# Attention of a fused transformer layer: wider PSUM reads, masked queries by DMA, and an order of its own for each engine

**Trace summary.** The page is one execution under the profiler, slowest core; times in us unless marked ns, Lnnn a source line. Parts: engine busy times, 40 slices in busy tenths (PEclk is TensorE's granted clock), DMA queues, the critical chain, the costliest instruction groups (busy, mean ns, idle before and its releaser), DMA issues. The chain is left out here.

```text
span 683.6 us, 23842 instructions
## 1 busy us (share of the span) xinstructions
PE 601.4 (88%) x8665; PEld 500.9 (73%) x8665; DVE 490.6 (72%) x1461; ACT 342.1 (50%) x870; POOL 287.2 (42%) x375
## 2 busy tenths in 40 slices
PE   1999998998995999999999588988989899889995
PEld 0787786887875899999999476766766676667773
DVE  3484565465575677777777566888888888878896
ACT  4538548548544444444444334555555555555542
POOL 2055064074072830000000303567666766666664
PEclk9999999999998899999999756999999999999997
DMA  9025535446156344445554502432443244323120
GB/s 306 34 106 200 198 138 204 164 152 217 74 199 234 113 129 154 152 150 152 156 164 128 156 23 67 131 95 66 144 142 95 66 157 130 95 66 95 34 66 32
DMA packets 62230, 88.60 MB, mean 130 GB/s; under 512 B 8532, under 2 KB 48436, under 8 KB 62132
## 3 DMA queue, kind: packets, MB, share of 16 engines
q1 hardware_dynamic: 52340, 66.61, 29.3%
q0 software_dynamic: 7520, 20.07, 9.3%
q10 hardware_dynamic: 2272, 0.53, 0.4%
HBM read 46.94 MB, written 40.24 MB: 128 GB/s over the span
## 5 line engine op out<-in xcount | busy, mean ns | idle before, releaser
L1703 POOL DMA_INDIRECT yg<-d_grouped_y,from_row x64 | 63.7, 996 | 15.5 <-issue 11.6
L986 ACT ACTIVATE silu<-e_up 128x176 f32<-128x176 f32 x72 | 22.9, 318 | 91.0 <-PE e_up L91 91.0
L89 PE MATMUL e_up<-wb,xb 128*128 x144 | 51.0, 354 | 1.5 <-DVE xb L1009 1.5
L1639 DVE TENSOR_TENSOR probs<-a_ring,causal_s 128x256 f32<-128x256 f32 x128 | 45.2, 414 | 9.3 <-PE a_ring L1400 8.9
L1545 ACT ACTIVATE hid<-a_ring,b 64x128 f32<-64x128 f32 x32 | 11.6, 363 | 79.0 <-PE a_ring L1428 75.8
L1528 ACT ACTIVATE with_mem<-a_ring 128x340 f32<-128x340 f32 x128 | 46.8, 447 | 4.5 <-PE a_ring L1381 4.5
L91 PE MATMUL e_up<-wb,xb 128*128 x144 | 46.9, 326 | 0.0
L90 PE MATMUL e_up<-wb,xb 128*128 x144 | 46.8, 325 | 0.0
L833 POOL TENSOR_TENSOR ticks<-lane 128x1 f32<-128x1 f32 x4 | 2.2, 561 | 97.7 <-DVE slot_i L746 97.7
L1418 PE MATMUL a_ring<-wo,attT 128*128 128x256 f32 x128 | 37.3, 416 | 6.5 <-ACT attT L1537 3.2
L1023 DVE TENSOR_TENSOR h_sb<-e_up,silu 128x128 f32<-128x128 f32 x72 | 21.0, 292 | 29.8 <-ACT silu L986 23.0
(11 more groups left out here) (290 smaller groups left out, 2064.6 us busy)
## 6 DMA issues: line engine op xcount, KB each, us to landing
v<-d_rows SPq DMA_DIRECT2D x77, 128.0 KB, 2.0
d_grouped_y<-y_sb SPq DMA_DIRECT2D x73, 128.0 KB, 1.9
d_v<-v_half SPq DMA_DIRECT2D x8, 544.0 KB
d_q<-halves SPq DMA_DIRECT2D x8, 512.0 KB
d_k<-halves SPq DMA_DIRECT2D x8, 512.0 KB
total<-d_base SPq DMA_DIRECT2D x8, 512.0 KB
out<-total SPq DMA_DIRECT2D x7, 512.0 KB, 3.9
v<-d_v SPq DMA_DIRECT2D x6, 544.0 KB
```

The costliest lines, as they stand in the source:

```text
L89: pe.matmul(out, a[0], b[0], start=start, stop=False)
L1639: dve.tensor_tensor(probs[:, j, :, :], ps[:, 0:4 * CH].rearrange("p (h i) -> p h i", i=CH), causal[:, :].unsqueeze(1).broadcast_to([P, 4, ...
L1703: pool.indirect_dma_start(yg[tile % GATHERS][:, k, :], None, d["grouped_y"], bass.IndirectOffsetOnAxis(ap=c["from"][:, k, tile:tile + 1], ...
```

**Timings so far.**

| | before |
|---|---|
| time, median of 3 runs | 671.49 us |
| profiled execution, span | 683.6 us |
| TensorE matmul busy | 601.4 us (88%), 8665 instructions |
| TensorE weight load busy | 500.9 us (73%) |
| VectorE busy | 490.6 us (72%), 1461 instructions |
| ScalarE busy | 342.1 us (50%), 870 instructions |
| GpSimd busy | 287.2 us (42%), 375 instructions |
| DMA moved | 88.60 MB |

**Computes.**

```python
def causal_linear_attention(q, k, v, chunk=128):
    ...
    def step(carry, xs):
        S, z = carry
        qc, kc, vcc = xs
        scores = jnp.einsum('bhid,bhjd->bhij', qc, kc) * mask
        num = jnp.einsum('bhij,bhje->bhie', scores, vcc) + jnp.einsum('bhid,bhde->bhie', qc, S)
        den = scores.sum(-1) + jnp.einsum('bhid,bhd->bhi', qc, z)
        out = num / jnp.clip(den, EPS)[..., None]
        S = S + jnp.einsum('bhjd,bhje->bhde', kc, vcc)
        z = z + kc.sum(2)
        return ((S, z), out)
...
        a_c = jnp.einsum('bhsd,hde->bhse', sq, M)
        n_c = jnp.clip(jnp.einsum('bhsd,hd->bhs', sq, z), EPS)[..., None]
        out_coarse = jnp.where(z.sum() < EPS, 0.0, a_c / n_c)
        a_f = jnp.einsum('bhsd,mhde->mbhse', sq, fine_memories)
        n_f = jnp.einsum('bhsd,mhd->mbhs', sq, fine_memory_norms)
        ...
        out_fine = (outs * w).sum(0)
        gprob = jax.nn.sigmoid(jax.nn.relu(coarse_repr @ eg_w1.T + eg_b1) @ eg_w2.T + eg_b2)
        memory_output = exp_prob * out_fine + (1.0 - exp_prob) * out_coarse
        output = gate * memory_output + (1.0 - gate) * local_output
        return output @ w_o.T
...
    x = x + attention(xn) + moe(xn)
```

**Change tried.** Queries masked by the parity of the head come by DMA into a zeroed tile `masked`, 16 pieces for each batch, in place of keys masked on ScalarE; `masked` also serves the tokens phase as its tile `hT`. With keys as weights, one matmul makes the scores of both heads of a pair (128 columns instead of twice 64). The seven banks become one PSUM tensor, so one instruction reads up to four neighbouring banks (scores), two (norms, values). The transposes of coarse output and keys share a bank and one read. The product of queries and state uses the masked queries, head parity by head parity, and the fold of the state is a plain copy. The gate uses Sigmoid and not Tanh. TensorE, ScalarE and VectorE each get an order of their own, in which the output projection runs three tiles behind instead of two.

```diff
-        hT = [sb(f"hT{i}", [P, len(SF) + 1, ST], F32R) for i in range(2)]
+        hT = [c["masked"][:, i, :, :].rearrange("p k (s n) -> p (k s) n", s=NS).bitcast(F32R) for i in range(2)]
...
+def masked_parts(c, d, b, s):
+
+    cols = slice(s * ST, (s + 1) * ST)
+    for r in range(2):
+        for q in range(PP):
+            rows = slice(32 * q + HD * r, 32 * q + HD * (r + 1))
+            yield c["masked"][rows, r, :, cols], d["q"][b, rows, :, cols]
...
+            link(pool.memset(c["masked"][:, :, :, :], 0.0))
...
+            for h in range(NS):
+                ahead += [(*piece, c["s_mq0"][h]) for piece in masked_parts(c, d, 0, h)]
...
+def tensor_order():
+    order = [("norms", 0, 0, j) for j in range(NB3)]
+    for i in range(len(TILES) + 3):
+        here = i < len(TILES)
+        if here:
+            order += [("scores", *TILES[i], j) for j in range(PP)]
+        if 0 <= i - 3 < len(TILES):
+            order.append(("oproj", *TILES[i - 3], 0))
+        if 0 <= i - 2 < len(TILES):
+            order.append(("outT", *TILES[i - 2], 0))
+        if not here:
+            continue
+        b, t = TILES[i]
+        order.append(("turned", b, t, 0))
+        if i + 1 < len(TILES):
+            order += [("norms", *TILES[i + 1], j) for j in range(NB3)]
+        order += [("state", b, t, 0), ("hidden", b, t, 0)]
+        if not i:
+            order.append(("mean", 0, 0, 0))
+        order += [("values", b, t, j) for j in range(2)]
+        if t < NT - 1:
+            order.append(("state", b, t, 1))
+        order.append(("local", b, t, 0))
+    return order
+
+
+def scalar_order():
+    order = [("norms", 0, 0, 0)]
+    for i in range(len(TILES) + 2):
+        if 0 <= i - 2 < len(TILES):
+            order.append(("outT", *TILES[i - 2], 0))
+        if i < len(TILES):
+            b, t = TILES[i]
+            order.append(("turned", b, t, 0))
+            if i + 1 < len(TILES):
+                order += [("norms", *TILES[i + 1], j) for j in range(2)]
+            order += [("hidden", b, t, 0), ("values", b, t, 0)]
+            if not i:
+                order.append(("mexp", 0, 0, 0))
+            order.append(("gate", b, t, 0))
+        if 0 <= i - 1 < len(TILES):
+            order.append(("rows", *TILES[i - 1], 0))
+    return order
+
+
+def vector_order():
+    order = [("norms", 0, 0, 0), ("scores", 0, 0, 0), ("qmean", 0, 0, 0), ("fold", 0, 0, 0), ("norms", 0, 1, 0),
+             ("mean", 0, 0, 0), ("fold", 0, 0, 1), ("weights", 0, 0, 0)]
+    for i in range(1, len(TILES)):
+        order += [("local", *TILES[i - 1], 0), ("scores", *TILES[i], 0)]
+        if i > 2:
+            order.append(("oproj", *TILES[i - 3], 0))
+        order += [("coef", *TILES[i - 1], 0), ("rest", *TILES[i - 1], 0), ("fold", *TILES[i], 0),
+                  ("fine", *TILES[i - 1], 0)]
+        if i + 1 < len(TILES):
+            order.append(("norms", *TILES[i + 1], 0))
+        if TILES[i][1] < NT - 1:
+            order.append(("fold", *TILES[i], 1))
+    last = TILES[-1]
+    order += [("coef", *last, 0), ("fine", *last, 0), ("local", *last, 0), ("rest", *last, 0)]
+    return order + [("oproj", *tile, 0) for tile in TILES[-3:]]
+
+
+TENSOR_ORDER, SCALAR_ORDER, VECTOR_ORDER = tensor_order(), scalar_order(), vector_order()
+RING = [x for x in TENSOR_ORDER if x[0] != "state"]
...
+def in_pieces(name, b, t, most):
+
+    n = {"scores": PP, "norms": NB3, "values": 2}[name]
+    banks = [TURN[name, b, t, j] % NR for j in range(n)]
+    cuts = [0, *(j for j in range(1, n) if banks[j] != banks[j - 1] + 1), n]
+    if len(cuts) == 2 and n > most:
+        cuts.insert(1, n // 2)
+    return list(zip(cuts, cuts[1:]))
+
+
+MOST = {"scores": 4, "norms": 2, "values": 2}
+PIECES = {(name, b, t): in_pieces(name, b, t, most) for name, most in MOST.items() for b, t in TILES}
...
+            def load_masked(b, s):
+
+                since(sp, ready["local"], (b - 1) * NT + (s + 1) * TS)
+                for to, source in masked_parts(c, d, b, s):
+                    sp.dma_start(to, source).then_inc(s_mq[s], 16)
...
+                elif what == "turned":
+                    since(pe, s_coarse, n + 1)
+                    for m in range(KC):
+                        pe.transpose(ps[:, m * P:(m + 1) * P], coarse_of[t % 2][:, m * P:(m + 1) * P],
+                                     c["ident"][:, :])
+                    for m in range(KC):
+                        mm = pe.transpose(ps[:, (KC + m) * P:(KC + m + 1) * P], skT[:, m, tok], c["ident"][:, :])
...
-                        for i in range(4):
-                            for h in range(2):
-                                of = slice(t * P + h * CH, t * P + (h + 1) * CH)
-                                for q in range(PP):
-                                    rows, m, r = slice(32 * q, 32 * (q + 1)), i // 2, i % 2
-                                    mm = pe.matmul(to[q][h * CH:(h + 1) * CH, i * CH:(i + 1) * CH],
-                                                   masked[r][rows, m, of], sq_of[b % 2][rows, m, of],
-                                                   start=True, stop=True)
...
+                    to = [ps] + [use_bank(pe, (what, b, t, i)) for i in range(1, PP)]
+                    for m in range(KC):
+                        for h in range(2):
+                            of = slice(t * P + h * CH, t * P + (h + 1) * CH)
                             for q in range(PP):
                                 rows = slice(32 * q, 32 * (q + 1))
+                                mm = pe.matmul(to[q][h * CH:(h + 1) * CH, m * 2 * CH:(m + 1) * 2 * CH]
+                                               .rearrange("p (r i) -> p r i", r=2),
+                                               skT[rows, m, of], masked[rows, :, m, of], start=True, stop=True)
...
+                    def before_chunk(hs, first):
+                        since(pe, s_state, b * STATES + 2 * t + hs[-1])
                         for m in range(KC):
-                            mm = pe.matmul(ps[:, 0:H], attT[t % 2][:, m, :], c["wo"][:, m, :],
-                                           start=(m == 0), stop=(m == KC - 1))
-                    elif what == "coarseT":
-                        since(pe, s_coarse, b * NT + t + 1)
-                        for m in range(KC):
-                            mm = pe.transpose(ps[:, m * P:(m + 1) * P], coarse_of[t % 2][:, m * P:(m + 1) * P],
-                                              c["ident"][:, :])
-                    elif what == "hidden":
-                        since(pe, s_coarseT, b * NT + t + 1)
-                        for m in range(KC):
-                            mm = pe.matmul(ps[0:G1, 0:P], c["w1"][:, m, :], coarseT[:, m, :],
-                                           start=(m == 0), stop=(m == KC - 1))
-                    elif what == "values":
-
-                        to = [ps, use_bank(pe, (what, b, n, 1))]
-                        for n_done, g in enumerate((0, 2, 1, 3)):
-                            if n_done % 2 == 0:
-                                since(pe, s_probs, b * NT * 4 + t * 4 + n_done + 2)
-                            for h in range(2):
-                                of = slice(h * CH, (h + 1) * CH)
-                                for i in range(4):
-                                    m, pair, r = g // 2, 2 * (g % 2) + i // 2, i % 2
-                                    mm = pe.matmul(to[h][VC * i:VC * i + HE, g * CH:(g + 1) * CH], v_of[of, b % 2, t, 4 * g + i, :],
-                                                   probs[of, pair, 2 * m + r, :], start=True, stop=True)
-                                if g == 3:
-                                    mm.then_inc(ready["values"], 1)
-                        continue
-                    elif what == "local":
-
-                        def before_chunk(h, first):
-                            since(pe, s_state, b * STATES + 2 * t + h)
-                            of = slice(h * CH, (h + 1) * CH)
-                            for m in range(KC):
-                                mm = pe.matmul(ps[of, m * HH * VC:(m + 1) * HH * VC]
-                                               .rearrange("p (h e) -> p h e", e=VC)[:, :, 0:HE],
-                                               sq_of[b % 2][:, m, t * P + h * CH:t * P + (h + 1) * CH],
-                                               state[(2 * t + h) % 3][:, m, :].rearrange("p (h e) -> p h e", e=HE),
-                                               start=(first and m == 0), stop=True, skip_group_check=not (first and m == 0))
-                            return mm
-
-                        if t:
-                            for h in range(2):
-                                before_chunk(h, True)
-                        since(pe, s_valT, b * 2 * NT + 2 * (t + 1))
-                        for g in range(4):
-                            mm = pe.matmul(ps[:, g * P:(g + 1) * P], valT[:, g, :], c["ident"][:, :],
```

(111 more changed lines are left out.)

537 lines of the change are left out of this document (260 added, 277 removed).

**Predicted.** TensorE and VectorE, both close to full in attention, were taken as the bound. A gain of 0.65 us a tile, 21 us for 32 tiles, with about 2 us won at the start and lost in the tail, gave 650 us (633 to 667).

**After the run.** Faster: a run takes 3.6% less time than it did.

The changed kernel takes 648.75 us (median of 4 runs, 645.73 to 655.66; the slowest is left out of the comparison as disturbed); the kernel before took 671.68 us on the same chip. The ratio is 0.9642, with a 95% interval of 0.9596 to 0.9688. The profiled execution before was itself long (span 683.6 us against a median of 671.49), that of after was not (643.9 us), and 7.6 us of their difference lies ahead of attention, whose first matmul starts at 384.58 us before (not at about 405 us) and 376.94 us after. Another 11.4 us lies in the first three tiles, 42.0 us before and 30.6 us after: in the kernel before the scores of the first tile alone took 7.3 us, with 4.7 us in which TensorE stood, and the granted clock stayed at 0.50 until about 419 us, against 402 us after. How much of that is the change is not known.

The account below looks back on a forecast made before the run.

Parts of the forecast that it names:

- TensorE gains little in work: Attention scores: 32 instructions of 128 columns stream the same columns as 64 of 64, so only 0.05 us a tile counted.
- VectorE, forecast at 0.4 us a tile: Attention on VectorE: wide scores reads at 1.15 us for 1.4, an addition of 0.14 us gone, fine product saving 0.05.
- Fewer waits from the new order: Attention on TensorE: half of its unfilled 0.7 us a tile closes, part of it the same gain as VectorE's.
- The parts said to cost nothing: Attention: zeroing and 64 small loads lie beside other work; folds as copies cost what they cost now.
- The way to a slower kernel: Attention: TensorE waits for the fold behind one wide scores read; tile grows 0.3 us, kernel 681 us; slower 0.09.

**Why the time was right, and the sum behind it was not.**

The forecast was 650 us with a range of 633 to 667 us; the kernel took 648.75 us. The direction, the size and the range were right. The sum was not, since its largest real term had been set to almost nothing. That the total still came out within 1.3 us is luck: the merged scores gave some 16 us more than was counted for them, the wide reads gave less than was counted, and parts counted at nothing cost about 6 us.

**The main cause is the merged scores.** With keys as weights and the masked queries of both heads side by side, 32 TensorE instructions of 128 columns a tile replace 64 of 64 columns. With that one part undone the changed kernel took 674.84 us in place of 648.75 us, 26.1 us more (30 us by the ratios to the kernel before, each on its own chip). With the old order of items restored, the same edit took the kernel from 652.57 to 670.56 us, 18.0 us, on one chip. The next part, the wide reads, cost 8.5 us when undone (13.6 us by the ratios).

**The failed step: "TensorE gains little in work".** The forecast argued that the same number of columns is streamed and counted 0.05 us a tile. Undisturbed, the scores step fell from 0.84 to 0.62 us, so 0.22 us a tile, and splitting the products again made it 0.94 us and lengthened the shortest usual tile by 0.32 us. That is about 10 us for 32 tiles. The remaining 8 to 16 us are not in the length of the instructions. Two other things grow with the split. One is time in which TensorE stands with no semaphore to wait for, mostly inside a group of matmuls: from 17.4 to 28.9 us in attention in the new order, and from 14.5 to 20.4 us in the old one. The other is time at the lower clock: from 410 to 620 us the granted clock was 0.98 in the changed kernel and 0.93 with the scores split, and 0.98 and 0.95 in the pair with the old order. An estimate from these: 0.05 of 210 us is 10 us of full clock, and 0.03 is 6 us. The three terms add up to 32 us in the new order and 22 us in the old one, somewhat more than the 26 us (30 us by the ratios) and the 18 us measured; they may overlap in part. How much the clock took by itself no run separates. The two go together in the traces: in the changed kernel the granted clock was 0.50, the 1.2 GHz level, for over 3 us behind each of its two longest stalls, of 1.87 us at 442 us and of 3.05 us at 480 us.

The gain over the kernel before came in spite of the stalls. In its last 28 tiles they were 10.6 us at a granted clock of 1.00, and in the changed kernel 17.1 us. An undisturbed tile fell by 1.5 us, from 8.11 to 6.62 us, and the mean tile by only 0.67 us, from 8.43 to 7.75 us.

**What the stalls are.** They look like instructions that come late. This is an inference, and the traces bear it out closely. The stalls fall where nothing is waited for, and recur at the same place of the program: with the masked queries loaded in three steps and not in a burst, the stall after five of the 32 score instructions of one tile came again (1.96 us), and one of 1.10 us ahead of the last 14 value matmuls of another came at 624.41 us in one run and at 623.58 us in the other. The pages list a queue for instructions (columns: transfers, MB, share of 16 engines), here for the changed kernel and for that with the scores split:

```profile
q8 instruction: 66, 1.08, 0.7%
```

```profile
q8 instruction: 74, 1.21, 0.8%
```

That is 16.4 KB a transfer, and eight more transfers for 1024 more matmuls and as many weight loads, so the queue is TensorE's. The DMA view can be asked for the tenth of a microsecond in which a transfer begins. In the changed kernel, 480.50 to 480.60 us, inside the stall of 3.05 us that ended at 482.90 us, it shows one:

```profile
q8 instruction: 1, 0.02, 61.1%
```

All 15 stalls over 0.4 us in attention of the changed kernel ended 2.4 to 3.0 us after such a transfer began, and all 22 with the scores split 2.2 to 3.0 us after, while the transfers themselves come every 5.5 and 5.3 us in the mean. So TensorE goes on at a nearly fixed time after its transfer has begun, and the stall is long where the transfer began late. In the kernel before, the stalls of the first scores do not fit this; from 440 us on six of eight do, within 2.2 to 2.5 us. The Trainium skill, "Runtime: NRT & Kernel Launch", section "Instruction fetch mechanics", says that an engine's instructions are refilled in 16 KiB blocks through a DMA queue of the sequencer's own, and the size agrees. It also says that crossing a block is mostly hidden. Here 15 of the 46 transfers in attention came with a stall of over 0.4 us, the longest 3.05 us, so most were hidden and a third were not. Why a transfer begins late is open. With most bulk loads of attention left out the time fell by 5.3 us (3.1 us by the ratios) and 14.4 us of the stalls stayed, so traffic explains a small part at most. No run changed the instruction stream and nothing else.

**VectorE, forecast at 0.4 us a tile.** One wide read of the scores takes 1.22 us (estimated 1.15 us; four took 1.40 us in a chain), but only 13 of 23 tiles had one and not two, and the mean was 1.27 us a tile. The merged fine product takes 1.22 us (two took 1.28 us), and the folds as copies 0.43 us as before, as forecast. Yet the coarse product went from 0.50 to 0.68 us, for a reason that was not found, and gave back more than the wide reads had won. With every bank read alone again, on VectorE and ScalarE, the kernel was 8.5 us slower in the new order and 6.5 us in the old one: 0.20 to 0.27 us a tile. By the ratios it is 13.6 and 7.8 us, 0.24 to 0.42 us a tile, and the reads of ScalarE are in it. The term was more likely too large than right, by up to a factor of two.

**Fewer waits from the new order.** The forecast let half of TensorE's idle 0.7 us close. Its wait for the copied values did go, from 7.7 to 0.5 us in 180 us, but mostly by the wide reads: in the old order with a bank for the gate it was 2.4 us, with the scores split as well 1.9 us, and with every bank read alone too 5.8 us. And with the old order restored and the gate product in its own PSUM bank the kernel took 652.57 us, only 3.8 us above the changed one, or 8 us by the ratios to the kernel before on their chips. A first run with the old order took 668.25 us and seemed to credit it with 19.5 us; 21.5 us of that run were a wait for the gate's bank that the mixture of old order and new bank sharing had made.

**The parts said to cost nothing.** With order, scores and reads all undone the kernel took 677.09 us, against 670.69 us before on that chip. What was left was the masked queries by DMA, eight more TensorE instructions a tile for the product with the state, the transposes in one bank, the merged fine product, the copy folds and Sigmoid: 6.4 us slower together (9 us by the ratio; the four times spread over 11 us). The forecast had put the loads beside other work. Cutting most bulk loads won 3.1 to 5.3 us, at the edge of the noise, and spreading those of the masked queries changed nothing clear of it (1.6 us less by the medians, 1.5 us more by the ratios). Whether the loads cost anything is thus open, and how the 6.4 us divide was not tried.

**The sum on one chip**: 670.69 before, +6.4 for the remaining parts, -6.5 for the wide reads, -18.0 for the merged scores, gives 652.57 us (the last digit by rounding); and -3.8 for the order (a run on another chip) gives 648.75 us. It closes by its construction, as each term is the difference of two neighbours, and is no check. The parts lean on each other: the merged scores are worth at least 8 us more in the new order.

**The way to a slower kernel** that was named, TensorE held up by the folds behind one wide scores read, does not show: no wait of TensorE for a fold is in its list. A short wait for the scores read does, ahead of the products with the memories, 3.2 us in 7 times between 400 and 620 us.

**What to carry to other kernels.**

On a TensorE that is nearly full with many small matmuls, count instructions as well as columns: one product of 128 columns for two of 64 was worth 18 to 30 us of about 670, with the same columns streamed, in a dense stream most. Where an engine stands with nothing to wait for, ask the trace for the transfers of its instruction queue around that time, and for the granted clock behind it. When an ablation mixes old and new parts, read its waits before its time, as it can make a wait that neither kernel has. A time that lands on the forecast proves none of its terms; undoing the parts one by one does.

**What the runs showed of the hardware that was not expected.**

- TensorE can stand for 0.4 to 3.05 us with nothing to wait for, at the same place of the program in different runs. In the changed kernel each of the 15 such stalls ended 2.4 to 3.0 us after a 16.4 KB transfer of its instruction queue had begun. After the two longest, of 3.05 and 1.87 us, the granted clock was 0.50 for over 3 us; before the fall TensorE had been busy for 1.10 of 3 us and for 1.52 of 3 us.
- The stalls come with a dense stream. Over the last 28 tiles they rose from 10.6 us before to 17.1 us in the changed kernel, which has fewer instructions and shorter tiles. With the bank wait of 21.5 us in it, a kernel with the same 7929 matmuls had 7.7 us of them, against 17.4 us in the changed kernel: TensorE's waits elsewhere took their place.
- VectorE's coarse product, unchanged in shape and operands, took 501 ns before and 679 ns after, in the mean. One at 505.18 us with 0.67 us ran beside an addition of GpSimd that had begun at 504.31 us and took 1.26 us, and beside the next from 505.65 us on. In the kernel before one at 513.31 us took 0.43 us, though an addition of GpSimd ended only at 513.45 us and the next began at 513.53 us. All 30 behind 400 us in the changed kernel have about 0.60 us beside such additions; before, those of 0.42 to 0.44 us have at most 0.36 us. Whether that is the reason no run tests.
